# Norm rows of a decoder layer: by way of a buffer in memory, or from chip to chip memory directly

## The edit

The buffer `norm_dram`, its semaphore `norm_st`, the stores from ScalarE (`norms_out`) and those from SyncE for batch 0 are gone. SyncE waits for `norm1` and `norm_rest`, that is for the finished `n_piece`, and then moves each norm row of a stack half by a transfer of its own: one row of four heads by 512 floats, from four partitions into one. There are eight such transfers for each half c, sixteen for each batch. They stand in SyncE's order where the fetches from memory stood. The counts waited for on `norm_ld` double, and ScalarE's next write of `n_piece` waits for `norm_ld` of the batch before.

```diff
-            def norms_out_first(pb, c):
+            def norm_rows(pb, c):
 
                 sp.wait_ge(norm1, pb + 1)
                 sp.wait_ge(norm_rest, pb + 1)
-                for w in range(2):
-                    at = 64 * c + 32 * w
-                    sp.dma_start(norm_dram[w, c * HC:(c + 1) * HC],
-                                 n_piece[at:at + HC].bitcast(F32)).then_inc(norm_st, 16)
-
-            def norms_back(pb, c):
-
-                sp.wait_ge(norm_st, 64 * pb + 32)
-                src = norm_dram.rearrange("w (c z h) i s -> w c z i h s", c=C, z=2)
                 for w, stack in enumerate((k_stack, q_stack)):
                     for z in range(2):
-                        at = HALF * z + NORM + 2 * (1 - w)
-                        sp.dma_start(stack[at:at + 2, c * QUAD:(c + 1) * QUAD, :].bitcast(F32), src[w, c, z]).then_inc(norm_ld[c], 16)
+                        for i in range(2):
+                            src, at = 64 * c + 32 * w + QUAD * z, HALF * z + NORM + 2 * (1 - w) + i
+                            sp.dma_start(stack[at:at + 1, c * QUAD:(c + 1) * QUAD, :].bitcast(F32),
+                                         n_piece[src:src + QUAD, i:i + 1, :].bitcast(F32)).then_inc(norm_ld[c], 16)
...
-                norms_back(pb, 0)
+                norm_rows(pb, 0)
                 load(pb, 2, False)
                 load(pb, 3, False)
-                norms_back(pb, 1)
+                norm_rows(pb, 1)
...
-            norms_out_first(0, 1)
-            norms_back(0, 1)
+            norm_rows(0, 1)
...
-                        pe.wait_ge(norm_ld[c], 64 * (b + c))
+                        pe.wait_ge(norm_ld[c], 128 * (b + c))
...
             def norm_1(pb):
                 act.wait_ge(norm_mm, pb + 1)
-                act.wait_ge(norm_st, 64 * pb - 32)
+                act.wait_ge(norm_ld[0], 128 * pb - 128)
+                act.wait_ge(norm_ld[1], 128 * pb)
                 act_fn(n_piece[:, 0, :], m_ps[1][:], ACT.Copy).then_inc(norm1, 1)
-
-            def norms_out(pb):
-
-                act.wait_ge(norm_rest, pb + 1)
-                act.wait_ge(norm_ld[1], 64 * pb)
-                for c in range(C):
-                    for w in range(2):
-                        at = 64 * c + 32 * w
-                        act.dma_start(norm_dram[w, c * HC:(c + 1) * HC], n_piece[at:at + HC].bitcast(F32)).then_inc(norm_st, 16)
...
             norm_1(1)
-            exps(0, 6, (0,))
-            norms_out(1)
-            exps(0, 6, (1, 2))
+            exps(0, 6)
```

More of the change, by code:

```diff
@@ L99, in decoder_layer @@
         piece_dram = nc.dram_tensor("piece_dram", [B * 2 * C, BLOCKS, P, S], F32).ap()
-        norm_dram = nc.dram_tensor("norm_dram", [2, H, 2, S], F32).ap()
         w_low = {n: sb(n + "_low", [P, C, E], F32R) for n in ("wq", "wk", "wv")}
@@ L170, in decoder_layer @@
         piece_st = [sem(f"piece_st{u}") for u in range(4)]
-        norm_st = sem("norm_st")
         stack_ld = [sem(f"stack_ld{c}") for c in range(C)]
@@ L971, in period @@
                     ctx_transposed(n)
-                if prep:
-                    norms_out(n + 1)
                 if scores:
```

## What the kernel has to compute

```python
# x: (4, 512, 256); 16 heads of 16
qh, kh, vh = (heads(x @ W) for W in (Wq, Wk, Wv))
q_norm = jnp.sum(qh * qh, axis=-1, keepdims=True)
k_norm = jnp.sum(kh * kh, axis=-1, keepdims=True)
qk = jnp.einsum('bhsd,bhtd->bhst', qh, kh)
dist = jnp.maximum(q_norm - 2.0 * qk + jnp.swapaxes(k_norm, -2, -1), 0.0)
scores = jnp.exp(-gamma[None, :, None, None] * SCALE * dist)
scores = jnp.where(jnp.triu(ones, k=1), scores, 0.0)
attn = merge(jnp.einsum('bhst,bhtd->bhsd', scores, vh)) @ Wo
x = layernorm(x + attn)
x = layernorm(x + tril(x_ctx @ x_ctx.T) @ x)        # per batch
x = layernorm(fake_quant(x) @ fake_quant(weight).T + bias + x)
```

## The kernel as it stood

| | |
|---|---|
| median of three runs | 235.34 us |
| profiled execution, its own time | 237.35 us |
| its span in the trace | 235.6 us |
| mean granted clock of TensorE | 0.967 of full speed |
| busy: TensorE, VectorE, ScalarE, GpSimd | 206.0, 157.2, 139.5, 111.5 us |
| chain that ended last: TensorE, VectorE, ScalarE, transfers | 53%, 17%, 11%, 7% of the span |
| of it, transfers from `norm_dram` into `q_stack` | 3% |
| of it, transfers from `n_piece` into `norm_dram` | 2% |

### Its profile

How to read it: one execution, slowest core, us unless ns; L and a number is a source line. 1 busy time by engine, 2 the same in 40 slices (tenths; PEclk the granted TensorE clock), 3 DMA queues, 4 the chain that set the end, 5 groups by cost and what they waited for, 6 DMA issues and landing times.

```text
span 235.6 us, 4044 instructions
## 1 busy us (share of the span) xinstructions
PE 206.0 (87%) x1415; PEld 135.5 (58%) x1415; DVE 157.2 (67%) x266; ACT 139.5 (59%) x229; POOL 111.5 (47%) x196
## 2 busy tenths in 40 slices
PE   6997999969999999979999999899799988959460
PEld 6564686545586657446857564586555557825130
DVE  3965764659339796753596977238966717769992
ACT  4776986983568677526868764677846210051255
POOL 7800483238343267537154664444885252230552
PEclk9999999997999999999999999999979999989995
DMA  5659759996980269949503897891000000000026
GB/s 179 200 193 222 134 163 352 199 286 170 172 189 3 81 220 203 320 113 175 101 0 136 243 193 257 163 174 43 1 0 1 3 0 3 0 0 0 31 79 247
DMA packets 16186, 30.92 MB, mean 131 GB/s; under 512 B 1560, under 2 KB 9112, under 8 KB 14824
## 3 DMA queue, kind: packets, MB, share of 16 engines
q1 hardware_dynamic: 15432, 29.77, 49.7%
q10 hardware_dynamic: 736, 0.92, 1.3%
HBM read 17.11 MB, written 13.57 MB: 130 GB/s over the span
## 4 chain that ended last, share of the span: by engine, by line
PE 53%; DVE 17%; ACT 11%; DMA 7%; issue 5%; POOL 4%; ACTq 1%; SPq 1%; DVEq 0%
PE o_ps L588 12%; PE s_ps L544 7%; PE m_ps L602 6%; PE m_ps L419 5%; PE m_ps L537 5%; PE m_ps L504 4%; DMA q_stack<-norm_dram 3%; PE m_ps L637 3%; DVE e_sb L1224 2%; POOL e_sb L1417 2%; ACT x2b L1044 2%; DMA norm_dram<-n_piece 2%; ACT e_sb L903 2%; ACT e_sb L895 2%; DVE e_sb L1107 2%
## 5 line engine op out<-in xcount | busy, mean ns | idle before, releaser
L1107 DVE TENSOR_SCALAR e_sb<-e_sb,clamp_hi,clamp_lo 128x1280 f32<-128x1280 f32 x64 | 59.3, 962 | 35.9 <-ACT e_sb L903 35.8
L1417 POOL TENSOR_SCALAR_AFFINE_SELECT e_sb<-e_sb 128x384 f32<-128x384 f32 x64 | 47.5, 743 | 65.3 <-DVE e_sb L1107 65.3
L895 ACT ACTIVATE e_sb<-s_ps 128x1024 f32<-128x1024 f32 x32 | 33.1, 1034 | 15.9 <-PE s_ps L544 15.8
L588 PE MATMUL o_ps<-e_sb,v_sb 128*32 128x128 f32 (+3 forms) x512 | 39.7, 446 | 2.1 <-POOL e_sb L1420 2.1
L903 ACT ACTIVATE e_sb<-s_ps 128x1024 f32<-128x1024 f32 x32 | 33.5, 1046 | 0.0
L544 PE MATMUL s_ps<-q_stack,k_stack 52*128 52x512 f32 (+2 forms) x192 | 28.2, 358 | 2.7 <-DMA q_stack<-norm_dram 2.0
L588 PEld LDWEIGHTS o_ps<-e_sb,v_sb 128*32 128x32 f32 x512 | 15.2, 111 | 23.6 <-issue 17.6
L544 PEld LDWEIGHTS s_ps<-q_stack,k_stack 52*128 52x128 f32 x192 | 19.4, 188 | 13.6 <-issue 6.5
L1420 POOL TENSOR_SCALAR_AFFINE_SELECT e_sb<-e_sb 128x128 f32<-128x128 f32 x64 | 22.7, 354 | 0.0
L544 PE MATMUL z_ps<-q_stack,k_stack 52*128 52x256 f32 x64 | 21.2, 331 | 0.9 <-ACT e_sb L899 0.9
L537 PE MATMUL m_ps<-square 128*128 128x512 f32 (+3 forms) x64 | 19.9, 467 | 1.1 <-DVE square L1113 1.0
(11 more groups left out here) (231 smaller groups left out, 375.4 us busy)
## 6 DMA issues: line engine op xcount, KB each, us to landing
piece_dram<-piece SPq DMA_DIRECT2D x14, 512.0 KB, 4.3
k_stack<-piece_dram SPq DMA_DIRECT2D x14, 384.0 KB, 5.9
q_stack<-piece_dram SPq DMA_DIRECT2D x14, 384.0 KB, 8.6
piece_dram<-piece SPq DMA_DIRECT2D x14, 256.0 KB, 4.2
x2b<-in_x SPq DMA_DIRECT2D x4, 512.0 KB, 5.5
c_in<-in_ctx SPq DMA_DIRECT2D x4, 512.0 KB, 11.8
out_x<-x2b SPq DMA_DIRECT2D x8, 256.0 KB, 2.1
norm_dram<-n_piece ACTq DMA_DIRECT2D x12, 32.0 KB
```

The source lines that it names most:

```text
L588: last = mm(o_ps[32 * q:32 * q + 32, 0:w], v_sb[:, j, head(n), :], e_sb[:, slot, KEY_AT[j]:KEY_AT[j] + w], start=(g % 2 == 0 and j == 3), ...
L895: act_fn(e_sb[:, slot:slot + 2, 0:S], s_ps[0][:].rearrange("p (h s) -> p h s", h=2), ACT.Exp).then_inc(exp_done, 1)
L1107: nc.vector.tensor_scalar(e, e, clamp_hi[:, head(h):head(h) + 1], clamp_lo[:, head(h):head(h) + 1], ALU.min, ALU.max).then_inc(clamped, 1)
L1417: g.affine_select(out=blocks, in_=blocks, compare_op=ALU.is_gt, fill=0.0, base=0, pattern=[[0, 3], [-1, P]], channel_multiplier=1)
```

## Expected

TensorE was taken to bound the kernel, 206.0 us busy of 235.6. Idle removed, 1.32 + 0.67 + 0.79 = 2.8 us, with little counted for the clock and a little taken off, gave 232.6 us, between 230.5 and 234.7.

## Measured

The edit saved 1.2% of the run time.

The kernel after takes 233.03 us (median of 18 runs, 231.60 to 234.38), beside 236.76 us for the kernel before on the same chips (234.08 to 241.63). The ratio is 0.9878, with a 95% interval of 0.9844 to 0.9911; of the 235.34 us that the prediction started from, that is 2.9 us. The ratio leaves out runs more than 1.5% longer than the fastest of the same kernel, of which the kernel before has more, so it is closer to 1 than that of the two medians.

The account below looks back on a forecast made before the run.

Parts of the forecast that it names:

- both waits for norm rows at the later borders: TensorE idle before the first product of batches 2 and 3, 1.32 and 0.67 us; both should go, 1.99 us.
- SyncE would issue eight transfers in 2.3 us: SyncE at the later borders: two transfers took 0.57 us, so eight take about 2.3 us, the last issued near 100.0.
- rows would be there 3.5 us after the last issue: Border of batches 1 and 2: the old 3.5 us delay puts rows at about 103.6, a microsecond before Gram products end.
- the 5.9 us predicted: Border of batches 1 and 2: norm pieces finished at 97.72 us, rows lie ready at about 103.6.
- ScalarE's issues cost 0.79 us at the first border: First border: ScalarE issues four stores between exponentials TensorE waits for; 0.79 us of idle on the chain goes.
- the clock: Gram products at the first border, 6.25 us against 4.55 us: shorter idle may return up to 1.7 us; little counted.
- take off a little for waits that come up behind the removed ones: Whole kernel: a small unstated deduction from the gain, for waits that appear once the removed ones are gone.
- The sum, 2.8 us: All three borders: 1.32 + 0.67 + 0.79 = 2.8 us of idle time removed.
- The strongest way to slower: Transfers queue behind pieces being written: rows 2 us later at two borders, clock 1.7 us each, about 240.5 us.

## Afterwards

### Why the prediction was right, and where its terms were off

A border is the place where TensorE goes from one batch's attention to the next one's; there are three. Ahead of each stand the norm products of the next batch and the sixteen Gram products (of the context with itself, `x_ctx @ x_ctx.T`), behind it the first distances of the next batch. The traces by stage, in us, worked out from the starts of TensorE's norm products ("norms 1" of batch 1, and so on) and of its Gram products ("to Gram products" ends where the last sixteen start, "rest" runs from there to the end); the waits for norm rows at the two later borders stand at the end. The second trace of the kernel before is of a long execution (239.49 us).

```
                              to      norms 1 to     to      to      to Gram   rest   waits for
                            norms 1  end of Gram  norms 2  norms 3  products          norm rows
before                       44.74      14.01      36.43    45.04    43.89    51.49   1.32 + 0.67
before, second trace         44.94      14.70      36.45    47.35    41.75    52.51   2.10 + 0
before, TensorE kept busy    45.63      12.37      36.48    43.96    41.98    51.48   0.21 + 0.17
trip kept, SyncE stores      45.10      12.59      37.18    44.80    43.03    51.50   1.05 + 1.21
direct rows, ScalarE stores  46.51      15.21      36.47    44.10    41.98    51.53   0 + 0
after                        45.53      11.41      36.44    43.68    43.29    51.45   0 + 0
after, second trace          44.98      12.60      36.48    43.70    41.80    51.44   0 + 0
after, sixteen transfers     44.92      12.54      36.43    49.30    48.53    51.48   3.90 + 3.88
```

The main cause of the gain of 2.9 us (ratio 0.9878, 0.9844 to 0.9911) is that two things stopped TensorE at the borders of batches and are gone: the norm rows' trip through memory, for which it waited, and ScalarE's issuing of the stores, which held up exponentials that it needed. The waits for norm rows were 1.99 and 2.10 us in the two traces of the kernel before and are nought in both of the kernel after. How the gain divides is known only roughly. With the stores moved to SyncE and the trip kept, the kernel had a ratio of 0.9938 (0.9884 to 0.9992), which puts about half on the stores; it still waited 1.05 and 1.21 us for norm rows, and 0.60 us more at the first border. With the rows moved directly and the stores left in unread, it had 0.9974 (0.9938 to 1.0011), which puts about four fifths on the stores, though there they cost more than they did before. The intervals do not allow a finer split.

- That both waits for norm rows at the later borders, 1.32 and 0.67 us, would go: right. They are nought in every trace with eight direct transfers ahead of the batch. But their 1.99 us was one execution's figure. Other traces with the trip have 2.10, 2.26 and 0.38 us. The time from the norm products to SyncE's first fetch varies from 5.7 to 8.2 us, and that from the fetch to TensorE's start, where it waited, from 3.0 to 4.9 us.
- That SyncE would issue eight transfers in 2.3 us, and rows would be there 3.5 us after the last issue: both wrong, and by luck they cancelled. An issue took 0.57 us, as long as the prediction took for two, and eight took 4.9 us. In the run with each row in two transfers, TensorE, already waiting, started 1.14 us after the end of the last issue (106.22 to 107.36). By that, as an estimate, the rows of the kernel after lie ready about 6.1 us after the norm pieces (95.97 to 102.12), against the 5.9 us predicted, and about 0.7 us before TensorE needs them. The design is close to its edge: with eight more issues the kernel waited 3.90 us at the border and one execution took 244.96 us.
- That ScalarE's issues cost 0.79 us at the first border: the idle time was right, the term for the stage too small. The 0.79 us are ScalarE's own gap; TensorE idled 0.89 us for it, and that gap is gone. From the norm products to the end of the Gram products the two traces of the kernel before take 14.01 and 14.70 us, those of the kernel after 11.41 and 12.60: 1.4 to 3.3 us less, 2.35 us in the mean. What goes beyond the gap is the clock. TensorE's granted clock, averaged over 15 us from the norm products, was 0.89 and 0.77 in the kernel before, 1.00 and 0.89 in the kernel after. The prediction named that and counted little of it. It does not come from the stores alone: without them the average was 0.89 also with the stores moved to SyncE and with each row in two transfers, so the clock fell in three of four such traces; it was 0.77 with the stores left in unread. With throwaway products in TensorE's gaps it was 1.00, and the stage took 12.37 us with ScalarE's gap of 0.78 us still there. How much of the lowered clock the stores brought stays open.
- That it would take off a little for waits that come up behind the removed ones: no such wait shows. The stage from the first border to the norm products of batch 2 is 36.43 to 36.48 us in every row but that of the trip kept with SyncE's stores, where the rows were first fetched at 57.42 us and TensorE idled 0.60 us at the first border too.
- The sum, 2.8 us, met the measured 2.9 us partly by luck, with a term that varies (the trip) and one that was too small (the first border). The parts as the traces show them, 1.99 or 2.10 us of waits and 1.4 to 3.3 us at the first border, come to 3.4 us or more; both traces of the kernel before are of executions above its median of 236.76 us (237.35 and 239.49). The traced executions of the two kernels lie 3.8 to 6.7 us of span apart, in part because the clock differs from one execution to the next: in the two traces of the kernel after, the stage before the last Gram products takes 43.29 and 41.80 us with no wait for norm rows in either.

The strongest way to slower was rows landing about 2 us later, behind the pieces still being written, with the clock falling behind the wait. Its price of about 240.5 us does not follow from its terms: 2 + 1.7 us at each of two borders on 235.34 us, less the 0.79 us, give about 242 us. Rows did come late once more transfers were issued ahead of them, by the time that SyncE took to issue them, and the clock fell to a mean of 0.62; with eight transfers there was just enough time.

On the clock, the Trainium skill, "TensorE: Matmul & The Clock Gate", section "HAM oscillation", describes a kernel in which waits for transfers send TensorE back to its lower clock, so that the work behind the wait starts slow. The runs agree: 0.62 of full speed behind a wait of 3.90 us, and 1.00 in the same stretch without the wait. It fell at the first border too, in the second trace of the kernel after, where TensorE's longest idle time between the norm products and the Gram products was 0.54 us.

On the transfers, the Trainium skill, "DMA: Bandwidth & Descriptors", section "Rules for kernel authors", advises to coalesce many small transfers into one large one, since below 64 KB they are mostly overhead. The overhead is there: 0.573 us of SyncE for a row of 8 KB and 0.56 us for half a row, 4 KB. Here, though, sixteen small transfers in one step had the rows of a batch's first distances ready sooner than four larger and eight middling ones (32 and 16 KB) in two steps, of which the second waited for the first to land.

### What to carry to other kernels

A trip through memory costs two landings and one wait between them, and here the wait varied from run to run; where the data is on chip already, a direct transfer can be worth more issues, as long as the issuing engine has idle time to put them in and the last issue plus about one microsecond is still ahead of the consumer. Count issues by their own duration for that form of transfer, not by a neighbour's. A short gap of TensorE should be priced with the clock that may fall behind it: the stage with a gap of 0.9 us took 1.4 to 3.3 us longer here, though the clock fell in some traces without that gap too.

### What was not expected of the hardware

- An issue of a transfer from chip memory into one partition took SyncE 0.573 us (8 KB) and 0.56 us (4 KB); one from memory into two partitions (16 KB) took 0.26 to 0.27 us, a store of 8 partitions (32 KB) 0.29 us. Size does not explain it; what does was not tried.
- ScalarE's four stores at the first border took 1.96 us in the one trace where SyncE issued at the same moment, and 1.55 to 1.57 us in the three where it did not. SyncE's four issues beside them took 2.44 us with the stores and without. That the one slowed the other is likely, but was not tried by itself.
- The same small trip through memory took from 5.7 to 8.2 us, counted from the norm products to the first fetch at the later borders, in four traces of three kernels. The runs with the trip spread over 5.4 us or more (234.08 to 241.63 in the kernel before), those with direct rows over 2.8 us or less.
